# Moving the value projection of the last batch of a cross-attention into that batch

## Time and profile before

| what | value |
|---|---|
| median of three runs | 1474.97 us (1474.6 to 1480.98) |
| profiled execution | 1468.6 us, span 1466.8 us |
| TensorE matmul busy | 1341.1 us, 91% |
| VectorE busy | 998.1 us, 68% |
| ScalarE, GpSimd busy | 646.5 us, 691.3 us |
| value fills L1991, all batches | 1248 matmuls |
| key fills L1981, all batches | 768 matmuls |
| maxima L2458 | 512 instructions, 573 ns each |
| exponentials L2246 | 416 instructions, 595 ns each |

### The profile page before, as it was taken

One profiled execution on the slowest core, in us unless ns is written; L12 is line 12 of the kernel. 1 busy time (PEld: TensorE's weight loads), 2 busy tenths in 40 slices (PEclk: granted clock), 3 DMA queues, 4 the chain that ended last, 5 costly groups with the idle time before them and its releaser, 6 DMA issues. The chain is left out here.

```text
span 1466.8 us, 29125 instructions
## 1 busy us (share of the span) xinstructions
PE 1341.1 (91%) x11170; PEld 1088.4 (74%) x11170; DVE 998.1 (68%) x2019; ACT 646.5 (44%) x1230; POOL 691.3 (47%) x592
## 2 busy tenths in 40 slices
PE   7899768589978999999999999999999998699998
PEld 4556455479957888888888888888888877467787
DVE  6998653545656777877787778777767666454444
ACT  3556213310164655565555555555555533243322
POOL 0142002120244777977797678667866645131100
PEclk9999889789989999999999999999999987899999
DMA  9998126007256777877787778777866470220000
GB/s 361 422 380 314 73 102 230 1 0 244 75 137 182 193 186 194 234 198 182 195 234 197 181 196 238 190 172 202 219 156 146 98 165 24 79 115 0 1 0 29
DMA packets 107575, 240.11 MB, mean 164 GB/s; under 512 B 30218, under 2 KB 76634, under 8 KB 104746
## 3 DMA queue, kind: packets, MB, share of 16 engines
q1 hardware_dynamic: 89070, 216.75, 52.0%
q10 hardware_dynamic: 18368, 21.50, 4.3%
HBM read 152.96 MB, written 6.40 MB: 109 GB/s over the span
## 5 line engine op out<-in xcount | busy, mean ns | idle before, releaser
L2458 DVE TENSOR_REDUCE d_top<-psum 128x1 f32<-128x400 f32 (+2 forms) x512 | 285.5, 573 | 81.0 <-PE psum L2007 72.6
L1898 POOL TENSOR_TENSOR d_ring<-d_ring 128x512 f32<-128x512 f32 x224 | 289.5, 1292 | 68.5 <-ACT d_ring L2246 50.4
L2246 ACT ACTIVATE d_ring<-psum 128x512 f32<-128x512 f32 (+1 forms) x416 | 229.8, 595 | 170.1 <-PE psum L2025 127.7
L2025 PEld LDWEIGHTS psum<-d_queries,d_stack 100*128 100x128 f32 (+1 forms) x1664 | 209.9, 192 | 40.8 <-issue 25.7
L2025 PE MATMUL psum<-d_queries,d_stack 100*128 100x128 f32 (+1 forms) x1664 | 229.1, 279 | 9.2 <-DVE d_queries L2473 6.0
L2007 PE MATMUL psum<-d_stack,d_queries 96*128 96x400 f32 (+1 forms) x512 | 203.1, 400 | 6.4 <-DVE d_top L2458 4.9
L1991 PE MATMUL psum<-d_wv,d_rowsT 128*128 128x256 f32 (+1 forms) x1248 | 206.8, 283 | 0.0
L1991 PEld LDWEIGHTS psum<-d_wv,d_rowsT 128*128 128x128 f32 (+1 forms) x1248 | 192.7, 186 | 1.9 <-issue 0.5
L1835 POOL TENSOR_TENSOR d_rowsT<-shared,d_rowsT 128x768 fp32r<-128x768 f32 (+2 forms) x62 | 118.6, 1915 | 149.2 <-ACT d_rowsT L2217 149.2
L1981 PE MATMUL psum<-d_rowsT,d_wk 128*128 128x384 f32 (+2 forms) x768 | 158.5, 355 | 11.8 <-DVE d_bv L2618 7.3
L1981 PEld LDWEIGHTS psum<-d_rowsT,d_wk 128*128 128x128 f32 x768 | 132.9, 192 | 23.3 <-DVE d_bv L2618 7.4
(11 more groups left out here) (419 smaller groups left out, 2153.8 us busy)
## 6 DMA issues: line engine op xcount, KB each, us to landing
d_stack<-d_stage SPq DMA_DIRECT2D x384, 200.2 KB, 4.3
a_cT<-ctxT_dram SPq DMA_DIRECT2D x14, 1601.0 KB, 13.8
a_cR<-ctx_rows_dram ACTq DMA_DIRECT2D x12, 1664.0 KB, 11.0
shared<-moe_w_dram SPq DMA_DIRECT2D x16, 1024.0 KB, 10.2
shared<-row_stds_dram SPq DMA_DIRECT2D x16, 801.0 KB, 6.5
shared<-ctxT_dram SPq DMA_DIRECT2D x32, 384.0 KB, 6.8
shared<-ctx_rows_dram SPq DMA_DIRECT2D x12, 896.0 KB, 5.9
shared<-ctx_rows_dram SPq DMA_DIRECT2D x12, 768.0 KB, 5.6
```

Of the source, the lines that this page charges most:

```text
L1898: pool.tensor_tensor(sums[:, 0, m, :], first, ring[:, slot_of(u, m, c), :], ALU.add)\
L2025: last = pe.matmul(ps[0:w, S_BANK + (m + c) % 2, j * P:(j + 1) * P], stack[0:STACKED, m, j, c * P:c * P + w], queries[0:STACKED, m, j, :], ...
L2246: act.activation(ring[0:w, slot_of(u, m, c), :], ps[0:w, S_BANK + (m + c) % 2, :], ACT.Exp)\
L2458: dve.tensor_reduce(top[:, m, v:v + 1], ps[:, M_BANK + v % 2, 0:min(w, S - s0)], X, ALU.max)\
```

```diff
+    KEYS_FIRST = [f for f in ORDER if f[0] == "k"] + [f for f in ORDER if f[0] == "v"]
     FILL_AT = [{0: (0, 1), 1: (2, 3), 2: (4,), 3: (5,), 4: (6,), 5: (7,)},
                {0: (8, 9), 1: (10, 11), 2: (12,), 3: (13,), 4: (14,)}]
+    KEYS_AT = [{0: (0,), 1: (1,), 2: (2,), 3: (3,)}, {0: (4,), 1: (5,), 2: (6,), 3: (7,)}]
+    VALUES_AT = {g: (KEYS + g,) for g in range(len(GROUPS))}
...
+    def order_of(b):
+        return ORDER if b < B - 1 else KEYS_FIRST
...
+    def fills_at(b, m, g):
+
+        if b < B - 2:
+            return b + 1, FILL_AT[m].get(g, ())
+        if b == B - 2:
+            return b + 1, KEYS_AT[m].get(g, ())
+        return b, () if m else VALUES_AT[g]
...
-                    for k, a, c in steps:
+                    for i, (k, a, c) in enumerate(steps):
+                        if i % BETWEEN == 0 and tops:
+                            find_top(*nxt, tops.pop(0))
...
-                    if m == 0:
+                    if m == 0 and b < B - 1:
                         wait(pe, "d_fill", FILLS * (b + 1))
+                if b == B - 1 and m == 0 and c % 2 == 0:
+                    wait(pe, "d_fill", FILLS * b + KEYS + c // 2 + 1)
...
-                    ahead = fills or m == 0
+                    ahead = b < B - 1 or m == 0
                     for g, chunks in enumerate(GROUPS):
+                        filled, ns = fills_at(b, m, g)
                         tops = list(range(*TOP_AT[g])) if ahead and g in TOP_AT else []
                         for c in chunks:
                             score(b, u, m, c)
-                        if fills:
-                            for n in FILL_AT[m].get(g, ()):
-                                tops = fill(b + 1, 1 - u, n, tops, nxt)
-                        for v in tops[0:1 if fills else 3]:
+                        for n in ns:
+                            tops = fill(filled, filled % 2, n, tops, nxt)
+                        early = 1 if ns else 3
+                        for v in tops[0:early]:
                             find_top(*nxt, v)
```

More of the change, by code:

```diff
@@ L1623, in width, with key_number @@
         return P if c < NC - 1 else SL
-    def key_number(n):
-        return sum(kind == "k" for kind, _, _ in ORDER[:n + 1])
+    def order_of(b):
+        return ORDER if b < B - 1 else KEYS_FIRST
+    def key_number(b, n):
+        return sum(kind == "k" for kind, _, _ in order_of(b)[:n + 1])
+    def fills_at(b, m, g):
[4 more added lines that the diff above has]
+        return b, () if m else VALUES_AT[g]
     def quarter_of(chunk):
@@ L1698, in batches @@
             for b in range(B):
-                one(b // 2, b % 2, rows=b < B - 2, fills=b < B - 1)
+                one(b // 2, b % 2, rows=b < B - 2)
         def wait(eng, name, value):
@@ L1917, in before, with batch @@
                 return (b, 0) if m else (b - 1, 1)
-            def batch(i, u, rows=True, fills=True):
+            def batch(i, u, rows=True):
                 b = 2 * i + u
@@ L1968, in fill @@
                 bank = F_BANK + (FILLS * u + n) % 2
-                kind, j, q = ORDER[n]
+                kind, j, q = order_of(b)[n]
                 before = (b, n - 2) if n >= 2 else (b - 1, FILLS + n - 2)
-                if ORDER[before[1]][0] == "k":
-                    wait(pe, "d_lows", KEYS * before[0] + key_number(before[1]))
+                if order_of(before[0])[before[1]][0] == "k":
+                    wait(pe, "d_lows", KEYS * before[0] + key_number(*before))
                 else:
@@ L2115, in batch @@
                             denominators(*before(b, u, m)[::2])
-                        for v in tops[1 if fills else 3:]:
+                        for v in tops[early:]:
                             find_top(*nxt, v)
@@ L2254, in batch @@
                             exp(b, u, m, c)
-                        if fills:
-                            for n in FILL_AT[m].get(g, ()):
-                                take_fill(b + 1, 1 - u, n)
+                        filled, ns = fills_at(b, m, g)
+                        for n in ns:
+                            take_fill(filled, filled % 2, n)
                         if g == STDS_AT and m == 0 and RESIDENT <= b + RESIDENT - 1 < B:
@@ L2442, in take_low @@
             def take_low(b, u, n):
-                kind, m, q = ORDER[n]
+                kind, m, q = order_of(b)[n]
                 if kind == "k":
@@ L2508, in batch @@
                     nxt = (b, 1) if m == 0 else (b + 1, 0)
-                    ahead = fills or m == 0
+                    ahead = b < B - 1 or m == 0
                     for g, chunks in enumerate(GROUPS):
-                        lows = FILL_AT[m].get(g, ()) if fills else ()
+                        filled, lows = fills_at(b, m, g)
                         if g == 0 and (m or not first):
@@ L2514, in batch @@
                         for n in lows[0:1]:
-                            take_low(b + 1, 1 - u, n)
+                            take_low(filled, filled % 2, n)
                         if g == HEADS_AT and (m or not first):
```

## The result

The changed kernel takes 1490.2 us (median of 5 runs, 1485.59 to 1494.12) against 1476.9 us for the kernel before: ratio 1.0092, 95% interval 1.0069 to 1.0114, so slower by 0.9%. The forecast was 1463 us. Each stage time is that of one traced execution. What lies ahead of the 15th batch is the same work in all six traces of this document, and it ended between 1142.8 and 1150.6 us, so a few us between two kernels' times need not come from the change.

The account below looks back on a forecast made before the run. The prediction took TensorE, busy 9.97 of 10 us at full clock, as the limit in the 15th batch. Savings of 8 us there and 3.4 in the last batch, about 11.5 us, gave 1463 us, from 1451 to 1473.

Parts of the forecast that it names:

- The 15th batch gives 8 us: 15th batch, bounded by TensorE: moving out seven value fills, about 10.5 us of matmuls, was to save 8 us.
- the way to the other side: 15th batch without value fills: gaps halve the clock, about 11 us more, kernel ends at 1486 us; slower had 0.09.
- The first half of the last batch gives 3.4 us: Last batch, first half: value fills keep TensorE busy at full clock, about 25 us instead of 28.4, saving 3.4 us.
- The second half, left as it was in the sum: Last batch, second half, without fills: no change counted, since its gaps can halve the clock again.

## Why the prediction was wrong

Main cause: in the changed kernel VectorE must take the low part of each key fill (what ScalarE's rounded copy of it leaves out) before the group's maxima, and in groups 2 and 3 of the 15th batch that makes TensorE wait 1.8 us four times and then run at half its clock. Putting the low part behind the maxima, with nothing else altered, brought the 15th batch from 68.2 to 46.2 us and the kernel to 1470.9 us (ratio to the kernel before 0.9965), where the change as made has 1490.2 (ratio 1.0092).

- **The 15th batch gives 8 us: this step failed.** It took 19.4 us more (48.8 to 68.2). The prediction counted VectorE's 9.2 us of maxima in each half as a rate that TensorE has to keep to, and the key fills as TensorE's work alone. It missed that a key fill has a follower on VectorE, and that the program puts it ahead of the maxima: fill end, copy on ScalarE (0.58 us), low part (0.62 us), first maximum, third score block. With every value fill left in place and only the key fills made single, the four waits were there too (1.8 to 1.9 us each), and the batch took 58.2 us.
- **The Trainium skill bears on that order.** Its page TensorE: Matmul & The Clock Gate (section Architectural detail: the array is 16× 32×32, not 1× 128×128) says of ScalarE and VectorE that they "are strict FIFO". The trace agrees: VectorE stood idle for 1.21 us on the low part although score blocks lay ready for it.
- **The half clock was named as the way to the other side, with 0.09 for slower.** Its price, 11 us in the 15th batch, was too small (19.4). It was also worked out wrong: 11 us takes the batch as two halves of 22.95 us, but the first took 25.8, so two halves of 28.4 us are 8 us more than the batch before. And the gaps came from the order of VectorE, not from missing value fills alone. With the waits filled by matmuls whose results are thrown away, the batch took 55.4 us at a granted clock of 0.91 instead of 68.2 at 0.66: 12.8 us were the clock. Of the 9.2 us from 55.4 down to 46.2, about 8 are the delay of the maxima itself, an estimate from the two traces: 6.3 us of idle matmuls and 4.4 us of waits for maxima, against 2.8 us of waits with the low part behind the maxima.
- **Missing value fills also halve the clock, if nothing takes their place.** With the value fills moved but the key fills in pairs in groups 0 and 1, as before the change, the waits for maxima were at most 0.62 us, yet the batch took 59.4 us and the clock fell to 0.78 and 0.67 in its halves. So something had to take the place of the value fills beside the maxima, and the spread key fills do for most of the batch; what spoiled it was the place of their low parts.
- **Even well ordered, the gain was over-sized.** With the low part behind the maxima the batch gave 48.8 - 46.2 = 2.6 us, not 8. VectorE is busy for 35.9 of those 46.2 us (18.79 + 17.07), TensorE waits 2.8 us for maxima, and the clock is at half for the last 6 us. The kernel as a whole then gained 7.1 us (1478.0 to 1470.9) of the 11.5 forecast.
- **The first half of the last batch gives 3.4 us: right in mechanism, a little short.** It took 26.4 instead of 28.4 us, 2.0 less, at a clock of 0.90: TensorE was busy throughout, but began at the half clock that the 15th batch left it (eight score matmuls 1.95 us at first, 1.11 some 6 us later). The forecast of about 25 us also took off 4.3 us for four key fills that had taken 2.65 + 2.14 = 4.8; with that put right it would have been 24.7. The second half, left as it was in the sum, took 30.8 instead of 30.5.

In sum the two batches grew by 19.4 - 2.0 + 0.3 = 17.7 us in the traces; the medians differ by 13.3 us, and the traced execution of before was quicker than the timed ones.

## What to carry to other kernels

When a piece of work moves to another place on one engine, follow it through every engine that handles it afterwards and read what stands behind it in their programs: here one instruction of 0.62 us, waiting at the head of VectorE's order, held up the maxima that TensorE was waiting for. Taking work away from a TensorE that bounds its stage is worth only what the next engine and the clock leave (2.6 of about 10.5 us of value matmuls here, with the low part behind the maxima), and can cost more than it saves when the gaps it opens bring the half clock. To tell a wait's own cost from the clock's, fill the wait with matmuls that compute nothing.

## What the runs showed of the hardware

The longest wait does not tell how much of a batch runs at the half clock. With the value fills put back in the 15th batch and its key fills single, four waits of 1.8 to 1.9 us left a mean clock of 0.97 over the batch, with one dip of some 4 us. With the value fills moved and the key fills in pairs in groups 0 and 1, waits of at most 0.62 us for maxima brought it to 0.78 and 0.67 in the two halves. The Trainium skill's page TensorE: Matmul & The Clock Gate (section A second HAM failure mode: psum-queue depth-cycling) describes a kernel whose short, frequent idles between groups of matmuls make the clock swing; the second of these runs agrees, with 0.44 to 0.62 us of idling before the fall.

Once at half, the clock can stay there long after the last wait. In the changed kernel eight score matmuls took 1.80 to 1.97 us from 1158.6 to 1177.9 us, and 1.11 us again only at 1183.8. The waits in that stretch were one of 1.78 us and three of 0.33 to 0.34 us, the last over by 1171.0 us; from 1171.4 to 1183.0 us TensorE was busy for all 11.6 us, at a granted clock of 0.50. With the value fills put back, the dip behind the third wait was over within 4 us (granted clock 0.55 from 1184.5 to 1188.3 us, 1.00 behind). What makes the difference stays open.
